# Scores and maxima of layer 1 as fp32 products on row tiles of 32 rows

### What does this kernel compute?

```python
# layer 1
xn = layer_norm(x, norm_w, norm_b)
q = (xn @ q_w + q_b).reshape(Bx, Tx, H, -1)
k = (xn @ k_w + k_b).reshape(Bx, Tx, H, -1)
att = jnp.einsum('bnhl,bmhl->bnmh', q, k)
att = att + (1.0 - mask) * -1000000.0
att = jax.nn.softmax(att, axis=2)
v = ((xn @ v_w + v_b) * src_mask[:, :, None]).reshape(Bx, Tx, H, -1)
y = jnp.einsum('bnmh,bmhl->bnhl', att, v).reshape(Bx, Tx, Dx)
e = jax.nn.silu(emb) @ emb_w + emb_b
scale, shift = jnp.split(e[:, None, :], 2, axis=2)
h = layer_norm(y, sb_norm_w, sb_norm_b) * (1.0 + scale) + shift
return x + jax.nn.silu(h) @ out_w + out_b
```

### What does the change do?

q and k of layer 1 are kept whole in fp32, not split. Heads are regrouped: bank j holds head j of each of the four 128-wide parts c. Maxima and scores are made by fp32 products of one head, 32 rows by 128 columns; four heads of one part stand on the four groups of 32 partitions and write into four banks. The maxima now come from the whole q and k. The key mask is added by a bf16 product per bank, and the maxima are subtracted by one bf16 product on 32 rows per head. A step now covers one sequence with all four banks, instead of one chunk with one bank. The zero-padded copies, their fills and their DMA are gone, as are the lower parts of q and k on VectorE. The calls of all engines are put in a new order, some other tiles move to other banks, and the ring grows from 5 to 8.

```diff
-RING = 5
+RING = 8
...
-        kT = sb("kT", [P, 2, C, 2, T], F32R)
-        qT = sb("qT", [P, 2, C, 2, T], F32R)
-        prob = sb("prob", [P, 4, HC, T])
+        kT = sb("kT", [P, PAIRS, C, 2, T])
+        qT = sb("qT", [P, PAIRS, C, 2, T])
+        prob = sb("prob", [P, 2, HC, C, T])
...
-        q_wide = sb("q_wide", [P, HC, 2, C, 2, T], F32R)
...
-            def spread_k(p):
-
-                if p == 0:
-                    sp.wait_ge(wide_cleared, C)
-                sp.wait_ge(khi_done, C * (p + 1))
-                for j in range(HC):
-                    part = slice(DH * j, DH * j + DH)
-                    sp.dma_start(k_wide[part, j].bitcast(F32).rearrange("p c s t -> p (c s t)"),
-                                 kT[part, 0].bitcast(F32).rearrange("p c s t -> p (c s t)")).then_inc(k_spread_in, 16)
-
-            def spread_q(p):
-                if p == 0:
-                    sp.wait_ge(wide_cleared, 3 * C)
-                sp.wait_ge(qlo_done, C * (p + 1))
-                for j in range(HC):
-                    part = slice(DH * j, DH * j + DH)
-                    sp.dma_start(q_wide[part, j].bitcast(F32).rearrange("p a c s t -> p (a c s t)"),
-                                 qT[part].bitcast(F32).rearrange("p a c s t -> p (a c s t)")).then_inc(q_spread_in, 16)
...
+            def k_out(p, h):
+                read_columns(p, kT, bank_a, QKB + C, h, k_done, k_read_out)
+
+            def q_out(p, h):
+                read_columns(p, qT, bank_b, QKB, h, q_done, q_read_out)
+
+            def expose(p, s, j):
+
+                n = 2 * p + s
+                if (p, s, j) == (0, 0, 0):
                     act.wait_ge(off_done, 1)
-                need(act, pv_done, (8 * p + n - 4) // 2 + 1)
-                act.wait_ge(score_done, 8 * p + n + 1)
-                k = 2 * p + n // C
-                nc.scalar.activation(prob[:, n % 4].rearrange("p h t -> p (h t)"), chunk_bank[n % 4], ACT.Exp,
-                                     bias=score_off[:, k:k + 1]).then_inc(exp_done, 1)
+                need(act, pv_done, 2 * (n - 2) + j // 2 + 1 if n > 1 else 0)
+                act.wait_ge(score_done, n + 1)
+                nc.scalar.activation(prob[:, s, j].rearrange("p c t -> p (c t)"), head_bank[j], ACT.Exp,
+                                     bias=score_off[:, n:n + 1]).then_inc(exp_done, 1)
...
+            for j in range(HC):
+                expose(0, 0, j)
+            x_norm(3, 0)
+            expose(0, 1, 0)
+            expose(0, 1, 1)
+            x_norm(3, 1)
+            expose(0, 1, 2)
+            expose(0, 1, 3)
...
-            def rough(p, n):
-
-                s, c, bank = n // C, n % C, chunk_bank[(n + 2) % 4]
-                if n == 0:
-                    pe.wait_ge(k_spread_in, 64 * (p + 1))
-                if n < 2:
-                    pe.wait_ge(qlo_done, C * p + 2 * n + 2)
-                    pe.wait_ge(qhi_done, C * (p + 1))
-                elif n < 4:
-                    if n == 2:
-                        pe.wait_ge(qlo_done, C * (p + 1))
-                    if n == 3:
-                        pe.wait_ge(klo_done, C * (p + 1))
+            def each_head(c, j):
+
+                return slice(j * DH, (j + 1) * DH), slice(c * T, (c + 1) * T)
+
+            def rough(p, s):
+
+                if s == 0:
+                    pe.wait_ge(k_read_out, C * (p + 1))
+                    pe.wait_ge(q_read_out, C * (p + 1))
+                else:
+                    pe.wait_ge(max_done, HC * (2 * p + s))
+                if (p, s) == (0, 0):
+                    pe.wait_ge(key_ready, 1)
+                    pe.wait_ge(pick_done, 2)
+                t0 = (2 * p + s) * T
+                for j in range(HC):
+                    part = slice(j * DH, (j + 1) * DH)
+                    nc.tensor.matmul(head_bank[j], adds_key[part], key_parts[part, t0:t0 + T].unsqueeze(1).broadcast_to([DH, C, T]),
+                                     start=True, stop=False)
+                for c in range(C):
+                    for j in range(HC):
+                        part, at = each_head(c, j)
+                        last = nc.tensor.matmul(head_bank[j][:, at], qT[part, p, c, s, :], kT[part, p, c, s, :],
+                                                start=False, stop=(c == C - 1))
+                last.then_inc(rough_done, 1)
+
+            def turn_max(p, s):
+
+                pe.wait_ge(max_copied, 2 * p + s + 1)
+                if p == 0:
+                    if s == 0:
+                        pe.wait_ge(v_read, 2 * PAIRS + 1)
                     else:
-                        pe.wait_ge(v_read, 2 * (PAIRS + p) + n - 1)
+                        pe.wait_ge(shift_split, 1)
+                elif s == 0:
+                    pe.wait_ge(v_read, 4 * PAIRS)
                 else:
-                    pe.wait_ge(max_done, 8 * p + n - 3)
-                t0 = (2 * p + s) * T
-                nc.tensor.matmul(bank, pick_off[:], rows[:, 0, t0:t0 + T].unsqueeze(1).broadcast_to([P, HC, T]),
-                                 start=True, stop=False)
-                nc.tensor.matmul(bank, qT[:, 0, c, s, :], k_wide[:, :, c, s, :],
-                                 start=False, stop=True).then_inc(rough_done, 1)
-
-            def turn_max(p):
-
-                pe.wait_ge(max_done, 8 * (p + 1))
-                nc.tensor.transpose(max_bank, shift_q[:], ident[:]).then_inc(max_turned, 1)
-
-            def scores(p, n):
-
-                s, c, bank = n // C, n % C, chunk_bank[n % 4]
-                if n == 0:
-                    pe.wait_ge(shift_split, p + 1)
-                    pe.wait_ge(q_spread_in, 64 * (p + 1))
-                    pe.wait_ge(pick_done, 2)
-                elif n >= 4:
-                    pe.wait_ge(exp_done, 8 * p + n - 3)
-                for k, (ks, qs) in enumerate(((0, 0), (0, 1), (1, 0))):
-                    nc.tensor.matmul(bank, kT[:, ks, c, s, :], q_wide[:, :, qs, c, s, :],
-                                     start=(k == 0), stop=False)
-                for h in range(HC):
-                    r = s * H + c * HC + h
-                    last = nc.tensor.matmul(bank[:, h * T:(h + 1) * T], pick[:, r:r + 1].broadcast_to([P, T]), shift_rows[:],
-                                            start=False, stop=(h == HC - 1))
+                    pe.wait_ge(z_done, 2 * (UNITS - 2) + 1)
+                nc.tensor.transpose(max_bank(p, s), shift_copies[:, s].rearrange("p k r -> p (k r)"), ident[:]).then_inc(max_turned, 1)
+
+            def scores(p, s):
+
+                pe.wait_ge(shift_split, 2 * p + s + 1)
+                if s == 0:
+                    pe.wait_ge(max_done, 2 * HC * (p + 1))
+                else:
+                    pe.wait_ge(exp_done, HC * (2 * p + s))
+                for c in range(C):
+                    for j in range(HC):
+                        part, at = each_head(c, j)
+                        nc.tensor.matmul(head_bank[j][:, at], kT[part, p, c, s, :], qT[part, p, c, s, :], start=True, stop=False)
+                    for j in range(HC):
+                        part, at = each_head(c, j)
+                        r = c * HC + j
+                        last = nc.tensor.matmul(head_bank[j][:, at], pick[part, r:r + 1].broadcast_to([DH, T]), shift_rows[part, s],
+                                                start=False, stop=True)
                 last.then_inc(score_done, 1)
 
-            def times_v(p, n):
-
-                s, c = n // C, n % C
-                if n == 0:
+            def times_v(p, s, j):
+
+                if j == 0:
+                    pe.wait_ge(v_masked, 2 * p + s + 1)
+                if (p, s, j) == (0, 0, 0):
                     pe.wait_ge(hot_set, 2)
-                    pe.wait_ge(v_masked, 2 * p + 1)
-                    if p == 0:
-                        x_read(UNITS - 1)
-                    else:
-                        pe.wait_ge(z_done, 2 * (UNITS - 1))
-                if n == C:
-
-                    pe.wait_ge(v_masked, 2 * p + 2)
-                    pe.wait_ge(y_read, 4 + 2 * p)
-                pe.wait_ge(exp_done, 8 * p + n + 1)
-                bank, k = half_bank(s, c // 2), c % 2
-                for h in range(HC):
-                    rows_of_h = slice(h * DH, (h + 1) * DH)
-                    nc.tensor.matmul(bank[rows_of_h, k * T:(k + 1) * T], v1[:, s, c * HC + h, :], prob[:, n % 4, h, :],
+                    x_read(UNITS - 1)
+                if (p, s) == (0, 1):
+                    if j == 0:
+                        pe.wait_ge(v_read, 4 * PAIRS - 1)
+                    if j == 2:
+                        pe.wait_ge(shift_split, 3)
+                if (p, s) == (1, 0):
+                    if j == 0:
+                        pe.wait_ge(shift_split, 4)
+                    if j == 2:
+                        pe.wait_ge(out_read, 2 * (UNITS - 2) + 1)
+                pe.wait_ge(exp_done, HC * (2 * p + s) + j + 1)
+                bank, k = half_bank(PAIRS + p, s, j // 2), j % 2
```

(161 more changed lines are left out.)

314 lines of the change are left out of this document (151 added, 163 removed).

### What does the profiler show before the change?

How to read it: one execution, slowest core, us unless ns; L and a number is a source line. 1 busy time by engine, 2 the same in 40 slices (tenths; PEclk the granted TensorE clock), 3 DMA queues, 4 the chain that set the end, 5 groups by cost and what they waited for, 6 DMA issues and landing times.

```text
span 174.1 us, 4192 instructions; the slowest of 8 cores (172.5 to 174.1 us)
## 1 busy us (share of the span) xinstructions
PE 166.2 (95%) x1364; PEld 134.3 (77%) x1364; DVE 120.9 (69%) x279; ACT 87.7 (50%) x140; POOL 60.9 (35%) x99
## 2 busy tenths in 40 slices
PE   5989999999999998799999999999999999999993
PEld 5879866768988877699777577677999777678783
DVE  5579999875688988798498497801282688707793
ACT  3869928268565375861443030864426003862450
POOL 6300197940399626160621320214212920201100
PEclk9999988889999999999999999999999999999999
DMA  3898996957633520258677940000005460000006
GB/s 88 257 302 247 290 312 201 296 204 275 211 120 122 146 99 0 91 150 295 192 261 234 224 133 0 4 0 4 0 4 121 90 152 0 4 2 4 2 0 241
DMA packets 7135, 23.40 MB, mean 134 GB/s; under 512 B 1221, under 2 KB 1477, under 8 KB 6858
## 3 DMA queue, kind: packets, MB, share of 16 engines
q1 hardware_dynamic: 6536, 22.04, 41.5%
q10 hardware_dynamic: 578, 1.10, 2.1%
HBM read 18.94 MB, written 1.05 MB: 115 GB/s over the span
## 4 chain that ended last, share of the span: by engine, by line
PE 79%; DVE 9%; issue 4%; DMA 3%; POOL 1%; ACT 1%; DVEq 0%; SPq 0%; ACTq 0%; POOLq 0%
PE bank_a L880 10%; PE bank_b L880 7%; PE bank_t L1085 5%; PE bank_b L1161 4%; PE bank_a L1161 4%; PE bank_a L838 4%; DMA res<-x 3%; PE bank_y L1048 2%; PE bank_b L838 2%; PE bank_t L838 2%; DVE yz L1509 2%; PE bank_a L843 2%; PE bank_t L901 2%; PE bank_a L901 2%; PE bank_y L1015 1%
## 5 line engine op out<-in xcount | busy, mean ns | idle before, releaser
L445 POOL TENSOR_TENSOR w_lo<-raw,w_hi 128x512 fp32r<-128x512 f32 x18 | 24.0, 1357 | 35.4 <-ACT w_hi L528 22.1
L528 ACT CAST w_hi<-raw 128x1024 fp32r<-128x1024 f32 x15 | 15.2, 1045 | 3.3 <-PE bank_a L892 3.3
L880 PE MATMUL bank_a<-xT_hi,w_hi 128*128 128x256 f32 x48 | 12.6, 295 | 1.0 <-DVE xT_hi L1357 1.0
L880 PE MATMUL bank_a<-xT_hi,w_lo 128*128 128x256 f32 x48 | 12.0, 282 | 0.0
L647 ACT ACTIVATE prob<-bank_a,score_off 128x512 f32<-128x512 f32 x8 | 5.4, 688 | 13.0 <-PE bank_a L1165 13.0
L416 POOL TENSOR_TENSOR y_rstd<-y_moments,eps 128x1 f32<-128x1 f32 x8 | 1.5, 189 | 28.3 <-DVE y_moments L1495 28.3
L451 POOL TENSOR_TENSOR v<-v,cols_sb 128x512 f32<-128x512 f32 x4 | 4.2, 1041 | 20.7 <-DVE v L1425 20.7
L1509 DVE TENSOR_SCALAR yz<-bank_y,film 128x128 f32<-128x128 f32 x26 | 8.7, 401 | 3.4 <-PE bank_y L1015 3.0
L880 PEld LDWEIGHTS bank_a<-xT_hi,w_hi 128*128 128x128 f32 x48 | 9.1, 190 | 2.3 <-issue 2.2
L431 POOL TENSOR_TENSOR res<-res,wide_rows 128x512 f32<-128x512 f32 x8 | 10.5, 1337 | 0.0
L809 PE MATMUL bank_a<-ident 128*128 128x128 f32 x56 | 8.7, 327 | 1.9 <-POOL ident L461 1.9
(11 more groups left out here) (272 smaller groups left out, 478.5 us busy)
## 6 DMA issues: line engine op xcount, KB each, us to landing
raw<-stream SPq DMA_DIRECT2D x32, 512.0 KB, 5.7
q_wide<-qT SPq DMA_DIRECT2D x8, 256.0 KB, 4.5
wide_rows<-wide ACTq DMA_DIRECT2D x2, 512.0 KB, 5.1
k_wide<-kT SPq DMA_DIRECT2D x8, 128.0 KB, 2.8
out<-res SPq DMA_DIRECT2D x3, 256.0 KB, 2.2
res<-x SPq DMA_DIRECT2D x2, 256.0 KB, 4.6
res<-x SPq DMA_DIRECT2D x1, 512.0 KB, 12.0
out<-res SPq DMA_DIRECT2D x2, 128.0 KB, 2.1
```

The source lines that it names most:

```text
L445: nc.gpsimd.tensor_tensor(out=w_lo[:, m, 2 * h + j], in0=raw[:, slot_of(i), j * D:(j + 1) * D], in1=w_hi[:, m, 2 * h + j].bitcast(F32), op ...
L528: nc.scalar.copy(w_hi[:, m, 2 * h:2 * h + 2].rearrange("p c d -> p (c d)"), raw[:, slot_of(i)]).then_inc(w_upper, 1)
L880: return nc.tensor.matmul(out, w[:, m, c, f * P:(f + 1) * P], x[:, c].rearrange("p s t -> p (s t)"), start=start, stop=stop)
```

### What were the times without the change?

| what | value |
|---|---|
| median of 3 runs | 174.73 us (174.72 to 175.21) |
| profiled execution, span of the slowest core | 174.1 us |
| spans of the eight cores | 172.5 to 174.1 us |
| granted TensorE clock, eight cores | 0.981 to 0.989 |
| TensorE (PE) busy | 166.2 us, 95% of the span |
| VectorE (DVE) busy | 120.9 us, 69% |
| ScalarE (ACT) busy | 87.7 us, 50% |
| GpSimd (POOL) busy | 60.9 us, 35% |
| chain of waits, share on PE | 79% |
| moved by DMA | 23.40 MB |

### What happened to the run time?

New time over old: 1.0536, so slower.

The changed kernel takes 184.44 us (median of 5 runs, 183.37 to 185.45), the kernel before, in the same session, 174.94 us. The ratio is 1.0536 with a 95% interval of 1.0491 to 1.0581: 5.4% slower. One of the five runs of the kernel before took 193.61 us in a slower state of the chip, and the ratio is formed without it.

What follows compares the result with a forecast made beforehand. The prediction took TensorE to set the pace from 100 us to the end. From 174.7 us it took 11.1 us of saved products and added 4 us of new waits: 167.6 us, range 162.5 to 173.0.

Steps and rivals of the forecast that it cites:

- The products: Layer 1 maxima and scores: fp32 row tiles run side by side, 40 ns a record, saving TensorE about 11.1 us.
- The rival: Layer 1 row tiles don't overlap, 99 ns a record, 25.3 us for 256; end at 179.7 us; slower given 0.12.
- The new waits: Layer 1, four reductions or exponentials, 2.7 us each time; other products partly fill them, 4 us of waits left.
- The ring: Weight buffers, 5 to 8: little to give where TensorE is never short of weights; no size given.
- the forecast gain of 7 us: Whole kernel: 11.1 us saved on TensorE against 4 us of new waits, from 174.7 to 167.6 us.

Runs made afterwards that it cites:

- idle products: Changed kernel plus 46 products with unread results in six TensorE waits of layer 1: 184.23 us, ratio 1.0522; with 33, after the three moves: 177.67 us, 1.0123.
- the three moves: Changed kernel, only calls moved: pair 1 maxima first, unit 3 y read-out between unit 2 u steps, unit 2 y turn behind half of q: 178.14 us, ratio 1.0184.

### Why was the prediction wrong?

**The cause.** The change makes the kernel 5.4% slower because the order of calls that comes with it puts TensorE behind VectorE and ScalarE in layer 1. Over the same calls TensorE idled 16.9 us, against 3.0 us before, and these 13.9 us more outweigh the 11 us of work that the cheaper products save. It is shown by moving three groups of calls in the changed kernel and nothing else, which brought it from 1.054 to 1.018 of the time before. That is 6.2 of the 9.4 us. The clock isn't what brought them: with idle products that hold it at 1.00 almost throughout, the kernel takes 1.052 of the time before in the old order and 1.012 with the moves. Of what is left, some 1.8 us lie in the first 80 us.

**The products: right in kind, two sizes off.** The step was that fp32 products of one head on 32 rows of the array run four side by side, and save TensorE about 11 us. They take 27 ns a record, and the work of TensorE over layer 1 fell by 11.4 us. The rival, a full weight load for each record at 99 ns, didn't occur. The Trainium skill, TensorEngine Tiling (Array Packing), Key Properties, says that tiles load weights and multiply independently of each other; four records every 0.11 us agree. The match of 11 and 11.4 is in part luck. The prediction put 40 ns a record, the 0.64 us that 16 records of the v products last, divided by 16; the next 16 start after 0.47 us, so the price was 29 ns. The fp32 products took 7.0 us instead of 10.2, and the bf16 products of mask and shift 2.9 instead of 1.9. Maxima and scores fell from 23.2 to 9.9 us, 13.3 less; where the other 2 us of work went isn't traced.

**The new waits: the step that failed.** It was said that v, output and embedding products fill the waits for four reductions and four exponentials, and that 4 us of waits would be left. It was 13.9 us. The prediction priced the four reductions or exponentials alone (2.7 us each time), not what stands ahead of them in VectorE's list. The largest wait, 3.1 us, comes from z, u and the lower part of u (the steps that make the input of the output products) of the first pair of sequences: they stand in VectorE's list ahead of the maxima of the second pair, with two waits for ScalarE, of 0.9 and 0.8 us. With the maxima put first, that stretch of the kernel got 1.7 us shorter, not 3.4, since the chain then ran into the next waits of 0.9 and 1.1 us. Others are a copy by ScalarE behind the read-out of k (1.8 us), and another near the end behind tanh and the upper part of u (2.4 us); the output products that stood there in the kernel before had been moved forward. The Trainium skill warns of this kind in TensorEngine Tiling (Array Packing), PSUM Bottleneck: after a 4x speed-up of TensorE by tiling, the reading of PSUM may become the bottleneck. The trace agrees in part: a reduction took as long as before (0.69 against 0.68 us), but while the products of a sequence take 1.1 us, their four reductions take 2.6.

**The clock: missed.** The prediction had no term for it. After the gaps TensorE ran four stretches at 1.2 GHz, about 5.6 us of product time in the profiled execution. Of that, little lay on the path: with the waits filled by idle products the clock was 1.00 on nearly every core and the time about the same (ratio 1.052). In the profiled execution the first stretch gave 1.6 us back, the ones beside VectorE's chains nothing: from the first mask product of the second pair to the last turn of y it is 36.47 us with idle products and 36.49 without. From the end of layer 0 on, idle products took 1.1 us off the median core in the old order (104.2 to 103.1 us) and 1.2 us after the three moves (98.1 to 96.9). So slow products and idle time can't simply be added as losses; a slow product beside a longer wait is free.

**The ring: wrong.** It was said that a ring of 8 has little to give, because TensorE was never short of weights before. With the ring alone put back to 5 the changed kernel took 188.3 us, 2.2% more, with 4.9 us of waiting for pieces. The kernel before had no such wait with 5 buffers, so that reading of it didn't carry over. What in the change made the larger ring necessary wasn't tried.

**The first 80 us.** They were taken as unchanged. The last products of queries with attention in layer 0 start 1.7 us later than before (median of the eight cores, 77.7 against 76.1 us), and every kernel with the moves or the idle products keeps that, as these lie behind it. The traces show where it comes from. Five short VectorE instructions make the scale and shift of layer 0 (`film`), and GpSimd's next lower weight parts wait for the last of them. One of the five before:

```profile
45.45 0.18 DVE L1562 SCALAR_TENSOR_TENSOR film<-one_plus,cols_sb 128x16 f32<-128x16 f32 x1
```

The same one after, and GpSimd beside it:

```profile
46.21 1.09 DVE L1546 SCALAR_TENSOR_TENSOR film<-one_plus,cols_sb 128x16 f32<-128x16 f32 x1
```

```profile
45.94 1.32 POOL L457 TENSOR_TENSOR key_parts<-key_off,key_less 128x512 bf16<-128x512 f32 x1
47.87 2.56 POOL L439 TENSOR_TENSOR w_lo<-raw,w_hi 128x512 fp32r<-128x512 f32 x2 [0.60 <-DVE film L1548]
```

The five start no later than before (median 43.4 against 43.5 us), but from the start of the first to the start of the last it is 0.9 us on all eight cores before and 2.1 to 2.7 us on seven cores of the change, where GpSimd works on the new key mask meanwhile. On the eighth core GpSimd had that work all but done (42.5 us), the five took 0.9 us, and layer 0's last such products started at 74.9 us, 2.4 us ahead of any other core of the change. From the start of those lower weight parts on it is 31.1 to 31.6 us to these products in both kernels. So the new GpSimd work beside VectorE is the likely cause; no run moved it away to show it.

**What stays open.** After the three moves the kernel is still 1.8% above the one before, and the forecast gain of 7 us hasn't come: over layer 1 it is no faster than the kernel before, with about 11 us less work and 14.1 us of idle TensorE. How much of that another order could fill, and how much the four banks per sequence force, wasn't tried.

### What carries over to other kernels?

When products get cheaper on an engine that was always busy, ask for each new gap what the other engines have in their lists before the call that ends it: the sum of the calls ahead, with their own waits, is the price, not the length of the one call. A step that fills all banks at once can turn a rolling hand-over into a chain of stages, and the order of calls has to be made again for it. Look for what used to fill the tail before moving it forward. And compare kernels on all cores from a common point on: here that separated a loss of 7.3 us in layer 1 from one of 1.7 us ahead of it, where the medians of the runs gave only the sum.

### What did the runs show of the hardware?

The clock of TensorE fell after small gaps, and not every time. In the changed kernel the v products at 111 us ran at half speed after gaps of 0.63 and 1.00 us; with the ring of 5 the same products after the same two gaps ran at full speed.

Two records of an fp32 product on a 32-row tile cost 27 ns each with four tiles at work, about the same as those of 32-column tiles before (a step of 0.47 us for 16 records, 29 ns), although the weights have 128 columns instead of 32.

VectorE instructions on 128x16 elements that took 0.18 us before took 0.77 and 1.09 us in the changed kernel, at 45.1 and 46.2 us, while GpSimd worked on 128x512 tiles.
